# Four graph layers on one core: preparation moved into layer one, weights split before its loop, its last group moved into layer two

## The chip, the cores and the metric

One of the eight cores of a Trainium2 chip runs the kernel. The core has TensorE (PE, matrix multiply, with its weight loads listed apart as PEld), VectorE (DVE), ScalarE (ACT), GpSimd (POOL) and SyncE (SP), which here only issues DMAs. Each engine works through its own queue in order and waits on semaphores. The metric is the device time of one execution in microseconds, the median of the runs.

## The reference

The input x has 64 graphs of 128 nodes with 256 features each, adj is one 128 x 128 matrix of zeros and ones. Four layers follow on each other, each with a residual and with a layer normalisation and a ReLU ahead of it:

```python
h = relu(layernorm(x)); x = x + L0(h)   # layer one: attention over a graph
#   hw = h W;  s1 = hw a1, s2 = hw a2;  e = leaky_relu(s1 + s2^T) * adj
#   L0 = elu(softmax(e) hw + beta * hw)
h = relu(layernorm(x)); x = x + L1(h)   # layer two: adj h W1 + bias
h = relu(layernorm(x)); x = x + L2(h)   # layer three: gated unit, 3 steps,
#   weights w3, w4, w5 (256 x 512) and u3, u5 (256 x 256)
h = relu(layernorm(x)); x = x + L3(h)   # layer four: 8-head attention,
#   weights Wq, Wk, Wv, Wo
```

## The kernel before

The 64 graphs are taken in 16 groups of four (GB = 4, G = 16); x stays in SBUF for the whole run. There is no scheduler: the order of work is what each engine's program says, one program for each engine and layer, and the programs of the four layers are run on one after the other on each engine, with semaphores between engines. `over_groups` writes the first and last groups out and loops over those between.

**Preparation** is a block of its own (`prepare`, line 108). SP issues group 0 of x, adj, the vector a, W and beta and groups 1 to 3 of x; POOL writes the identity matrix; PE turns adj round once; DVE makes the mask of layer four and `wa`, the products of W and a. At the end of the block all engines meet, and only then does layer one begin.

**Layer one** (`layer0`, line 224). For a group g, PE turns the normalised tokens round (`turn_tokens`), makes two rows of scores (`token_rows`), the scores (`scores`, with two rows of contraction), the product with W (`project`), turns the probabilities round (`turn_probs`) and multiplies them with hw (`attend`). ACT takes the results out of PSUM and does the exponentials. DVE makes the leaky scores (L563), the mask (L567), the maxima (L571), `combine`, which writes u (L588), `elu` (L615), `residual` (L621) and the sums for two norms (L186, L196). POOL clips u at zero (`low`, L538), makes bhw = beta * hw (L522) and the factors of two norms, four small instructions each (L204 to L209). The body for g on each engine works on group g and prepares g + 1 to g + 4, so that the tensors pass from engine to engine several times for each group.

The weights of layers two to four come in on SP behind all of x. They are needed as a high and a low part. The five gated weights are summed on DVE in the bodies of groups 12 and 13, turned round on PE (`turn_weights`, L356) in the bodies of groups 14 and 15 and behind them, taken by ACT (the high part, L458), and DVE subtracts (the low part, L608). The five straight weights (Wq, Wk, Wv, Wo and W1) are copied by ACT (L453) in the bodies of groups 12 to 15, and POOL subtracts (L529) in those of 14 and 15. In the last two groups DVE clips u itself (L596), and ACT makes the last bhw (L487).

**Layer two** (`layer1`, line 704). PE multiplies a group with adj (`gather`, 16 records, L779; that of group 0 stands at the end of layer one, L394) and then with W1 (`project`, 24 products, L794). ACT takes the high part of y (L725), DVE the low part (L822), adds the result to x (L832, once POOL has added the bias, L764) and makes the sums of the next norm, and POOL makes its factors. PE's `gather(1)` waits for all gated weights, its `project(0)` for all straight weights and for all of u.

**Layers three and four** follow in the same manner; the change leaves their loops as they are.

Of the kernel before, what the change touches and what calls it, by code (L numbers as in the profile page):

```python
# [15 lines left out]
F32 = mybir.dt.float32  # L16
# [6 lines left out]
GB = 4  # L23
# [27 lines left out]
def over_groups(eng, body, peel=2):  # L51
# [6 lines left out]
    for g in range(G - peel, G):  # L58
        body(g, g % 2)
# [22 lines left out]
AfterLayer0 = namedtuple('AfterLayer0', 'norm x_ready u_ready gated_lo straight_lo bias3_ready')  # L82
# [23 lines left out]


def prepare(nc, t, c):

    with ExitStack() as ctx:  # L110
        sb = lambda n, s, d=F32: ctx.enter_context(nc.sbuf_tensor(n, s, d))
        sem = lambda n: ctx.enter_context(nc.semaphore(n))
        a_bc = sb("a_bc", [128, 2, D])
        wa_prod = sb("wa_prod", [128, 2, C, D])
        not_adj = sb("not_adj", [128, N])
        bank = ctx.enter_context(nc.psum_tensor("prep_bank", [128, 512], F32))
        adj_landed, w_landed, cleared, ident_ready, transposed, evacuated, mask_half, prod_ready, wa_ready = map(sem, (
            'adj_landed', 'w_landed', 'cleared', 'ident_ready', 'transposed', 'evacuated', 'mask_half', 'prod_ready',
            'wa_ready'))
        block = ctx.enter_context(nc.Block())  # L120

        @block.sync
        def _(sp):
            load_x(sp, t, c, 0)
            sp.dma_start(c.adj[:], t['adj']).then_inc(adj_landed, 16)
            sp.dma_start(a_bc[:].rearrange("p a b -> p (a b)"),
                         row_of(t['L0_gnn_a'].rearrange("n a -> (n a)"), 2 * D)).then_inc(w_landed, 16)
            sp.dma_start(c.W0[:], rows_of(t['L0_gnn_W'])).then_inc(w_landed, 16)
            sp.dma_start(c.beta[:], row_of(t['L0_gnn_beta'], 1)).then_inc(w_landed, 16)
            for g in range(1, AHEAD):  # L130
                load_x(sp, t, c, g)
# [1615 lines left out]
```

## Time and profile before

| | |
|---|---|
| median of 3 runs | 1457.73 us (1453.46 to 1459.32) |
| the profiled execution | 1458.98 us, span 1457.2 us |
| PE busy | 1397.3 us, 96% |
| DVE busy | 1075.0 us, 74% |
| ACT busy | 978.5 us, 67% |
| POOL busy | 467.6 us, 32% |

The times of the trace count from the first instruction of the span. The 1.8 us between the span and the profiled execution's time lie outside of it. Layer one's preparation runs until 11 us, its groups until 212 us, layer two until 286 us, and layers three and four take the rest. A busy share over the whole span says little here, since the four layers have different limits; the page is read stage by stage.

### The profile page before, as it was taken

How to read it: one execution, taken by the hardware profiler on the slowest of the kernel's cores; microseconds unless marked ns; L12 is line 12 of the kernel's file. 1: busy time of each engine (PE TensorE's matmuls, PEld its weight loads, DVE VectorE, ACT ScalarE, POOL GpSimd, SP SyncE). 2: the span in 40 equal slices, each digit the busy share in tenths (PEclk: the TensorE clock that was granted, in tenths of full speed). 3: DMA queues.
4: the chain of work that ended last, by engine and by line, in shares of the span. 5: the costliest groups of instructions: out<-in, count | busy, mean ns of one | idle time of the engine just before them, and what ended most of it. 6: DMA issues, size and time to landing. Idle time of an engine off the chain costs nothing.

```text
span 1457.2 us, 27811 instructions
## 1 busy us (share of the span) xinstructions
PE 1397.3 (96%) x9561; PEld 1186.5 (81%) x9561; DVE 1075.0 (74%) x2017; ACT 978.5 (67%) x1826; POOL 467.6 (32%) x494
## 2 busy tenths in 40 slices
PE   4999979999999999999999999999998999999997
PEld 2666669888888888888888888888887888888886
DVE  3799999856665766756766667667577898898895
ACT  4888876655665656656566555666557888888885
POOL 2599978700000100100100001001014665665664
PEclk9999989999999999999999999999998999999998
DMA  9100000000000000000000000000000000000000
GB/s 310 39 0 0 0 1 1 1 1 1 0 1 0 0 0 0 0 0 0 0 0 0 0 0 0 0 0 1 1 1 9 23 22 29 22 22 29 22 26 33
DMA packets 23087, 21.63 MB, mean 15 GB/s; under 512 B 3329, under 2 KB 22145, under 8 KB 23041
## 3 DMA queue, kind: packets, MB, share of 16 engines
q1 hardware_dynamic: 23040, 21.05, 4.4%
q8 instruction: 25, 0.41, 0.1%
q14 instruction: 22, 0.17, 0.0%
HBM read 12.66 MB, written 8.39 MB: 14 GB/s over the span
## 4 chain that ended last, share of the span: by engine, by line
PE 62%; issue 15%; POOL 12%; DVE 7%; ACT 2%; POOLq 0%; DVEq 0%; ACTq 0%
PE l_pR L975 18%; PE l_pH L975 18%; PE l_pZ L975 9%; POOL l_logit L1546 7%; PE l_pT L1017 6%; PE l_pT L985 3%; POOL x_stream L1558 2%; DVE l_stats L186 1%; DVE x_stream L832 1%; PE l_pW L320 1%; PE l_pT L1000 1%; POOL rstd L207 1%; PE l_pT L1379 1%; DVE l_yT_lo L822 1%; DVE l_u L588 1%
## 5 line engine op out<-in xcount | busy, mean ns | idle before, releaser
L204 POOL TENSOR_TENSOR l_ve<-l_mv,eps 128x4 f32<-128x4 f32 x32 | 15.9, 497 | 759.6 <-DVE l_mv L196 759.4
L1546 POOL TENSOR_TENSOR l_logit<-l_logit,l_top 128x512 f32<-128x512 f32 x128 | 132.0, 1042 | 68.7 <-DVE l_top L1591 60.9
L1186 DVE TENSOR_TENSOR l_aT_lo<-l_pT,l_aT_hi 128x512 fp32r<-128x512 f32 x94 | 63.6, 690 | 120.7 <-ACT l_aT_hi L1104 120.7
L1586 DVE TENSOR_TENSOR l_logit<-l_pS,mask 128x512 f32<-128x512 f32 x128 | 84.8, 683 | 43.3 <-PE l_pS L1365 43.2
L1194 DVE TENSOR_TENSOR l_d<-l_hv,l_hT 128x1024 f32<-128x1024 f32 x48 | 59.3, 1235 | 74.4 <-ACT l_hv L1114 74.0
L1114 ACT ACTIVATE l_hv<-l_pH,bh 128x512 f32<-128x512 f32 x96 | 66.2, 689 | 68.0 <-PE l_pH L975 68.0
L1120 ACT ACTIVATE l_hT_hi<-l_hT 128x512 fp32r<-128x512 f32 x64 | 39.5, 634 | 103.3 <-DVE l_hT L1202 103.3
L1489 ACT ACTIVATE l_prob<-l_logit 128x512 f32<-128x512 f32 x128 | 80.3, 631 | 29.5 <-POOL l_logit L1546 27.0
L1017 PEld LDWEIGHTS l_pT<-adjT,l_nat 128*128 128x128 f32 x752 | 90.0, 191 | 5.4 <-issue 2.9
L1104 ACT ACTIVATE l_aT_hi<-l_pT 128x512 fp32r<-128x512 f32 x94 | 54.2, 593 | 59.3 <-PE l_pT L1017 59.3
L1017 PE MATMUL l_pT<-adjT,l_nat 128*128 128x128 f32 x752 | 92.0, 275 | 0.0
L1483 ACT ACTIVATE l_probT<-l_pT 128x512 f32<-128x512 f32 x128 | 70.0, 602 | 29.3 <-PE l_pT L1379 29.2
L1140 ACT ACTIVATE l_r<-l_pR,br 128x512 f32<-128x512 f32 x96 | 62.0, 680 | 38.3 <-PE l_pR L975 37.3
L1591 DVE TENSOR_REDUCE l_top<-l_logit 128x4 f32<-128x512 f32 x128 | 83.8, 676 | 0.0
L1151 ACT ACTIVATE l_z<-l_z,bz 128x512 f32<-128x512 f32 x96 | 64.2, 717 | 24.6 <-DVE l_z L1229 22.1
L1216 DVE TENSOR_TENSOR l_rh<-l_r,l_hT 128x512 f32<-128x512 f32 x96 | 63.2, 686 | 23.3 <-ACT l_r L1140 23.3
L1222 DVE TENSOR_TENSOR l_rh_lo<-l_rh,l_rh_hi 128x512 fp32r<-128x512 f32 x96 | 62.0, 687 | 24.8 <-ACT l_rh_hi L1146 24.8
L1607 DVE TENSOR_REDUCE l_total<-l_prob 128x4 f32<-128x512 f32 x128 | 79.8, 676 | 0.1
L975 PE MATMUL l_pH<-l_rh_hi,u5T_hi 128*128 128x512 f32 x192 | 79.1, 412 | 0.0
L975 PE MATMUL l_pH<-l_aT_hi,w5T_hi 128*128 128x512 f32 x192 | 78.8, 410 | 0.0
L975 PE MATMUL l_pR<-l_hT_hi,u3T_hi 128*128 128x512 f32 x192 | 75.5, 393 | 3.2 <-DVE l_aT_lo L847 3.2
L1379 PE MATMUL l_pT<-ident,l_prob 128*128 128x128 f32 x512 | 70.7, 283 | 5.8 <-ACT l_prob L1489 2.7
(259 smaller groups left out, 4548.3 us busy)
## 6 DMA issues: line engine op xcount, KB each, us to landing
x_stream<-in_x SPq DMA_DIRECT2D x16, 512.0 KB, 8.6
out<-x_stream SPq DMA_DIRECT2D x32, 256.0 KB, 2.1
l_raw_w<-in_L_gnn_w_w SPq DMA_DIRECT2D x3, 512.0 KB, 7.4
l_raw_u<-in_L_gnn_u_w SPq DMA_DIRECT2D x2, 256.0 KB, 8.0
a_bc<-in_L_gnn_a SPq DMA_DIRECT2D x1, 256.0 KB, 4.4
W<-in_L_gnn_W SPq DMA_DIRECT2D x1, 256.0 KB, 4.9
l_L_gnn_Wq<-in_L_gnn_Wq SPq DMA_DIRECT2D x1, 256.0 KB, 7.3
l_L_gnn_Wk<-in_L_gnn_Wk SPq DMA_DIRECT2D x1, 256.0 KB, 6.9
```

The costliest lines, as they stand in the source:

```text
L975: ins = pe.matmul(out[:], weight[wi][:, k, co * 128:co * 128 + 128], moving[mi][:, k, :], start=first and n == 0, stop=last and n == len(t ...
L1017: last = pe.matmul(pT[k][:, b * N:b * N + N], nat[:, b, k * 128:k * 128 + 128], c.adjT[:], start=True, stop=True)
L1114: act.activation(hv[:, co, :], pH[co][:], ACT.Tanh, bias=c.bh[:, co:co + 1]).then_inc(hv_tanh, 1)
L1151: act.activation(z[:, co, :], z[:, co, :], ACT.Sigmoid, bias=c.bz[:, co:co + 1]).then_inc(z_sig, 1)
L1186: dve.tensor_tensor(aT[1][:, k, :], pT[k][:], aT[0][:, k, :].bitcast(F32), ALU.subtract).then_inc(a_lo_ready, 1)
L1379: last = pe.transpose(pT[r % 2][:, m * N:m * N + N], prob[p][:, r, m, :], c.ident[:])
L1483: act.activation(probT[:, r, :], pT[r % 2][:], ACT.Copy).then_inc(probT_ready, 1)
L1489: act.activation(flat(prob[p][:, r]), flat(logit[:, r]), ACT.Exp).then_inc(prob_ready, 1)
L1546: pool.tensor_tensor(logit[:, r], logit[:, r], bcast(top[:, r], N), ALU.subtract).then_inc(shifted, 1)
L1586: dve.tensor_tensor(logit[:, r], pS[r][:].rearrange("p (m n) -> p m n", n=N), bcast_mid(c.mask[:], M), ALU.add).then_inc(masked, 1)
L1591: dve.tensor_reduce(top[:, r], logit[:, r], AX.X, ALU.max).then_inc(top_ready, 1)
L1607: dve.tensor_reduce(total[:, r], prob[p][:, r], AX.X, ALU.add).then_inc(total_ready, 1)
```

## The change

There are three parts.

- The preparation is no block of its own any more: its instructions stand at the head of layer one's programs. DVE takes the sums of group 0 first and the mask and wa behind them. Ahead of the first tokens, PE turns the identity matrix round 54 times into a bank that nobody reads.
- The five gated weights come in ahead of x's group 4 and are summed, turned round and split before the loop; PE's body of group 0 waits for all five. W1 is split in the bodies of groups 1 and 2. Wq to Wo are copied by ACT in the first four bodies of layer two and subtracted by POOL in its last four. POOL does `low` for every group and bhw for every group.
- The loop of layer one ends with group 14 on PE, ACT and DVE. What is left of group 15 (turn_probs, attend, combine, elu, residual, its norm) and the elu, residual and norm of group 14 stand between the first instructions of layer two.

The diff, cut to its core:

```diff
@@ SP, layer one @@
-            for g in range(AHEAD, G):
+            load_x(sp, t, c, 0)
+            sp.dma_start(c.adj[:], t['adj']).then_inc(adj_landed, 16)
...
+            for g in range(1, AHEAD):
                 load_x(sp, t, c, g)
-            for k, w in [*w_raw.items(), *u_raw.items()]:
+            for k, w in [*u_raw.items(), *reversed(w_raw.items())]:
                 sp.dma_start(w[:], rows_of(t[f'L2_gnn_{k}_w'])).then_inc(gated_landed, 16)
-            for (k, _), raw in zip(straight, straight_raw):
+            for g in range(AHEAD, AHEAD + 4):
+                load_x(sp, t, c, g)
+            sp.dma_start(w1_raw[:], rows_of(t['L1_gnn_weight'])).then_inc(w1_landed, 16)
+            for g in range(AHEAD + 4, G):
+                load_x(sp, t, c, g)
...
@@ PE, layer one @@
+            def warm_up(count):
+                for _ in range(count):
+                    pe.transpose(pO[0][:, 0:N], c.ident[:], c.ident[:])
+            def turn_weights():
+                pe.wait_ge(adjT_ready, 1)
+                for n in range(len(gated)):
+                    pe.wait_ge(gated_landed, len(gated) * 16)
+                    if n >= 2:
+                        pe.wait_ge(sums_ready, (1, 2, 4)[n - 2])
+                    if n >= 3:
+                        pe.wait_ge(gated_lo, n - 2)
...
+                if isinstance(g, int) and g == 0:
+                    pe.wait_ge(gated_lo, len(gated))
-                turn_probs(g)
+                turn_probs(pe, g)
...
-                if isinstance(g, int) and g >= G - 2:
-                    turn_weights((0, 1) if g == G - 2 else (2, 3))
...
+            pe.wait_ge(ident_ready, 1)
+            warm_up(14)
+            turn_adjacency()
+            warm_up(40)
             turn_tokens(0, 0)
+            pe.wait_ge(wa_ready, 1)
             token_rows(0, 0)
             scores(0)
+            project(0, 0)
             turn_tokens(1, 1)
-            project(0, 0)
-            over_groups(pe, body)
-            turn_weights((4,))
+            turn_weights()
+            over_groups(pe, body, end=G - 1)
@@ ACT, layer one @@
+                elif g + 3 - G < 2:
+                    next_norm(g + 3 - G)
...
             norm(0, 0)
-            norm(1, 1)
             take_hT(0, 0)
             take_rows(0)
             take_scores(0)
+            norm(1, 1)
+            probs(0)
             take_hT(1, 1)
+            take_hw(0, 0)
             norm(2, 0)
-            take_hw(0, 0)
-            probs(0)
-            over_groups(act, body, peel=4)
+            take_weights()
+            over_groups(act, body, peel=4, end=G - 1)
@@ POOL, layer one: body(g, p) @@
-                if exists(g, G - 2):
+                pool.wait_ge(u_ready, g * GB + GB)
...
+                pool.tensor_scalar(low[:], u[:], 0.0, None, ALU.min).then_inc(low_ready, 1)
...
-                if exists(g + 1, G - 1):
+                if exists(g + 1):
                     scale_hw(g + 1, 1 - p)
-                if isinstance(g, int) and g >= G - 2:
-                    low_straight((0, 1, 2) if g == G - 2 else (3, 4))
+                if isinstance(g, int) and g == 2:
+                    pool.wait_ge(w1_hi, 1)
+                    pool.tensor_tensor(c.W1[1][:], w1_raw[:], c.W1[0][:].bitcast(F32), ALU.subtract
+                                       ).then_inc(w1_lo, 1)
...
@@ layer two, ACT @@
+                if isinstance(g, int) and g == 2:
+                    behind.elu_exp(act, G - 1)
...
+                if isinstance(g, int) and g < 4:
+                    behind.straight_highs(act, g)
...
             take_y(0, 0)
+            behind.take_probT(act, G - 1)
+            behind.elu_exp(act, G - 2)
@@ layer two, POOL @@
+                if isinstance(g, int) and g in (2, 4):
+                    norm_factors(pool, c, behind.norm, G - 3 + g // 2)
+                if isinstance(g, int) and g >= G - 4:
+                    behind.straight_lows(pool, g - G + 4)
@@ layer two, PE: project, and ahead of the loop @@
+                    pe.wait_ge(behind.w1_lo, 1)
                     pe.wait_ge(behind.bias3_ready, 1)
+                    pe.wait_ge(behind.hw_ready, G * 2)
+                if isinstance(g, int) and g == 1:
                     pe.wait_ge(behind.u_ready, G * GB)
...
+            gather(0, 0)
+            behind.fold_bv(pe)
+            behind.turn_probs(pe, G - 1)
+            behind.attend(pe, G - 1, 1)
             over_groups(pe, body)
@@ layer two, DVE @@
+                if isinstance(g, int) and g == 2:
+                    behind.elu(dve, G - 1)
+                if isinstance(g, int) and g in (0, 2):
+                    behind.residual(dve, G - 2 + g // 2)
...
+                if isinstance(g, int) and g in (1, 3):
+                    behind.out_statistics(dve, G - 2 + g // 2)
+            behind.invert_totals(dve, G - 1)
             take_y(0, 0)
-            over_groups(dve, body)
+            behind.fold_bias3(dve)
+            behind.elu(dve, G - 2)
+            behind.combine(dve, G - 1, 1)
+            over_groups(dve, body, peel=4)
```

What this does to the queues is shown at three places. The first is TensorE at the start of layer one, before (h is the normalised tokens, l_pT and y are PSUM banks that take the turned tokens and the scores, l_raw_u and l_raw_w the gated weights as they come in):

```order
L147 MATMUL prep_bank<-ident,adj 128x128
...
L297 MATMUL l_pT<-ident,h 128x128 x8
L305 MATMUL y<-l_hT,wa 2x512 x2
L313 MATMUL y<-l_rows_b,l_rows_a 128x128 x4
L297 MATMUL l_pT<-ident,h 128x128 x8
L320 MATMUL l_pW<-W,l_hT 128x256 x8
L305 MATMUL y<-l_hT,wa 2x512 x2
```

and TensorE at the same place now:

```order
L371 MATMUL l_pO<-ident 128x128 x14
L375 MATMUL l_pP<-ident,adj 128x128
L371 MATMUL l_pO<-ident 128x128 x40
L338 MATMUL y<-ident,h 128x128 x8
L346 MATMUL l_pS<-l_hT,wa 2x512 x2
L354 MATMUL l_pS<-l_rows_b,l_rows_a 128x128 x4
L363 MATMUL l_pW<-W,l_hT 128x256 x8
L338 MATMUL y<-ident,h 128x128 x8
L389 MATMUL l_pO<-ident,l_raw_u 128x128 x8
L389 MATMUL l_pP<-ident,l_raw_w 128x128 x4
L389 MATMUL l_pO<-ident,l_raw_w 128x128 x8
L346 MATMUL l_pS<-l_hT,wa 2x512 x2
```

The identity came ahead of the tokens, the product with W ahead of the second tokens, and five weights to turn (20 instructions) ahead of the rows of group 1.

The second place is VectorE from combine of group 14 on (l_u; l_low is the clipped u, l_yT_lo the low part of y), before:

```order
L596 TENSOR_SCALAR l_low<-l_u 128x1024
L186 BN_STATS l_out_stats<-x_stream 128x6 x4
L196 BN_AGGR l_out_mv<-l_out_stats 128x2 x4
L608 TENSOR_TENSOR u3T_lo<-l_pT,u3T_hi 128x512
L608 TENSOR_TENSOR u5T_lo<-l_pT,u5T_hi 128x512
L576 RECIPROCAL l_rtotal<-l_total 128x4
L615 SCALAR_TENSOR_TENSOR l_ex<-l_u,l_ex 128x1024
L621 SCALAR_TENSOR_TENSOR x_stream<-l_ex,x_stream 128x1024
L588 SCALAR_TENSOR_TENSOR l_u<-l_pO,l_rtotal,l_bhw 128x256 x4
```

and VectorE from the norm's sums of group 13 on now:

```order
L275 RECIPROCAL l_rtotal<-l_total 128x4
L808 TENSOR_TENSOR l_yT_lo<-y,l_yT_hi 128x512 x2
L250 TENSOR_TENSOR bias<-l_pW,bias 128x256
L292 SCALAR_TENSOR_TENSOR l_ex<-l_u,l_ex 128x1024
L284 SCALAR_TENSOR_TENSOR l_u<-l_pO,l_rtotal,l_bhw 128x256 x4
L808 TENSOR_TENSOR l_yT_lo<-l_pY,l_yT_hi 128x512 x2
L298 SCALAR_TENSOR_TENSOR x_stream<-l_ex,x_stream 128x1024
L822 TENSOR_TENSOR x_stream<-l_pZ,x_stream 128x512 x2
L127 BN_STATS l_stats<-x_stream 128x6 x4
```

The first y of layer two is taken ahead of elu of group 14 and combine of group 15, and the clips and the low parts of the weights are gone from here.

The third place is GpSimd around the same point, before (from bhw of group 14 on):

```order
L522 TENSOR_TENSOR l_bhw<-l_hw,beta 128x1024
L204 TENSOR_TENSOR l_out_ve<-l_out_mv,eps 128x4
L205 TENSOR_TENSOR l_out_neg<-l_out_mv,minus 128x4
L207 TENSOR_TENSOR rstd<-l_out_ve,power 128x4
L209 TENSOR_TENSOR nmr<-l_out_neg,rstd 128x4
L529 TENSOR_TENSOR wq_lo<-l_L_gnn_Wq,wq_hi 128x512
L529 TENSOR_TENSOR wk_lo<-l_L_gnn_Wk,wk_hi 128x512
L529 TENSOR_TENSOR wv_lo<-l_L_gnn_Wv,wv_hi 128x512
```

and GpSimd from low of group 14 on now:

```order
L530 TENSOR_SCALAR l_low<-l_u 128x1024
L523 TENSOR_TENSOR l_bhw<-l_hw,beta 128x1024
L145 TENSOR_TENSOR l_out_ve<-l_out_mv,eps 128x4
L146 TENSOR_TENSOR l_out_neg<-l_out_mv,minus 128x4
L148 TENSOR_TENSOR rstd<-l_out_ve,power 128x4
L150 TENSOR_TENSOR nmr<-l_out_neg,rstd 128x4
L530 TENSOR_SCALAR l_low<-l_u 128x1024
L736 TENSOR_TENSOR x_stream<-x_stream,bias 128x1024 x2
L145 TENSOR_TENSOR l_ve<-l_mv,eps 128x4
```

The clip of groups 14 and 15 and bhw of group 15 came onto POOL's queue, ahead of layer two's first bias; the straight weights left it for the end of layer two.

## Rows read from the trace of the kernel before

**Rows 1.** Stages: window, us, busy (count) PE PEld DVE ACT POOL, PEclk, DMA, GB/s.

```profile
0.00:34.08 34.08, 14.99 (x45) 9.67 (x45) 12.18 (x40) 12.45 (x22) 7.06 (x25) 1.00 0.94 305
179.53:212.30 32.77, 22.00 (x108) 17.35 (x108) 31.44 (x68) 23.17 (x53) 24.36 (x29) 0.79 0.00 1
212.30:286.00 73.70, 73.70 (x635) 73.70 (x633) 66.01 (x186) 47.95 (x92) 61.07 (x76) 1.00 0.00 0
```

**Rows 2.** Timeline of the start: start us, us, engine, line, operation, [idle before].

```profile
11.03 1.41 DVE L186 BATCH_NORM_STATS2 l_in_stats<-x_stream 128x6 f32<-128x256 f32 x4 [0.43 <-PEq L110]
14.81 4.15 ACT L404 ACTIVATE h<-x_stream,nmr,rstd 128x256 f32<-128x256 f32 x8 [9.50 <-POOL nmr L209]
```

**Rows 3.** DMA issues of the first 3 us: KB each, us to landing.

```profile
x_stream<-in_x SPq DMA_DIRECT2D x1, 512.0 KB, 3.5
```

**Rows 4.** Timeline of TensorE, start of layer one.

```profile
19.98 3.57 PE L305 MATMUL y<-l_hT,wa 128*2 128x512 f32 x4 [1.07 <-ACT l_hT L411]
25.07 2.07 PE L313 MATMUL y<-l_rows_b,l_rows_a 2*128 2x128 f32 x8 [1.52 <-ACT l_rows_b L417]
27.07 1.97 PE L297 MATMUL l_pT<-ident,h 128*128 128x128 f32 x8
28.83 5.32 PE L320 MATMUL l_pW<-W,l_hT 128*128 128x256 f32 x16
34.08 1.88 PE L305 MATMUL y<-l_hT,wa 128*2 128x512 f32 x4
37.70 1.15 PE L313 MATMUL y<-l_rows_b,l_rows_a 2*128 2x128 f32 x8 [0.27 <-ACT l_rows_b L417]
38.78 3.72 PE L320 MATMUL l_pW<-W,l_hT 128*128 128x256 f32 x16
```

**Rows 5.** Two stretches at the start of layer four, columns as in rows 1.

```profile
1104.50:1110.80 6.30, 5.86 (x48) 4.93 (x48) 4.93 (x9) 3.50 (x7) 0.29 (x1) 0.50 0.00 0
1110.90:1114.00 3.10, 2.69 (x42) 2.30 (x43) 2.50 (x5) 3.10 (x8) 2.80 (x4) 1.00 0.03 8
```

**Rows 6.** Timeline of TensorE, end of the first of those stretches.

```profile
1108.46 1.97 PE L1379 MATMUL l_pT<-ident,l_prob 128*128 128x128 f32 x8
```

**Rows 7.** Timeline of the weights' steps, end of layer one.

```profile
191.64 1.04 PE L356 MATMUL l_pW<-ident,l_raw_w 128*128 128x128 f32 x8
...
195.91 0.58 ACT L458 ACTIVATE w5T_hi<-l_pW 128x512 fp32r<-128x512 f32 x1
```

**Rows 8.** Timeline of GpSimd, end of layer one.

```profile
182.28 2.77 POOL L538 TENSOR_SCALAR l_low<-l_u 128x1024 f32<-128x1024 f32 x1 [1.73 <-DVE l_u L588]
185.02 1.90 POOL L522 TENSOR_TENSOR l_bhw<-l_hw,beta 128x1024 f32<-128x1024 f32 x1
...
197.66 1.27 POOL L529 TENSOR_TENSOR wo_lo<-l_L_gnn_Wo,wo_hi 128x512 fp32r<-128x512 f32 x1
```

**Rows 9.** Timeline of VectorE, end of layer one.

```profile
183.85 0.66 DVE L602 TENSOR_TENSOR l_raw_w<-l_raw_w 128x512 f32<-128x512 f32 x1
...
185.74 1.72 DVE L567 TENSOR_TENSOR l_e<-l_e,adj 128x512 f32<-128x512 f32 x1
187.38 1.21 DVE L615 SCALAR_TENSOR_TENSOR l_ex<-l_u,l_ex 128x1024 f32<-128x1024 f32 x1
...
190.25 1.65 DVE L588 SCALAR_TENSOR_TENSOR l_u<-l_pO,l_rtotal,l_bhw 128x256 f32<-128x256 f32 x4
```

**Rows 10.** Timeline of VectorE, layer two, one group.

```profile
232.59 1.29 DVE L822 TENSOR_TENSOR l_yT_lo<-l_pY,l_yT_hi 128x512 fp32r<-128x512 f32 x2
...
235.25 1.41 DVE L186 BATCH_NORM_STATS2 l_stats<-x_stream 128x6 f32 x4 [0.17 <-DVE x_stream L832]
...
237.13 1.25 DVE L822 TENSOR_TENSOR l_yT_lo<-y,l_yT_hi 128x512 fp32r<-128x512 f32 x2
```

**Rows 11.** Timeline of GpSimd, layer two: factors of one norm, a bias.

```profile
223.09 0.20 POOL L204 TENSOR_TENSOR l_ve<-l_mv,eps 128x4 f32<-128x4 f32 x1 [0.53 <-DVE l_mv L196]
...
225.04 2.39 POOL L764 TENSOR_TENSOR x_stream<-x_stream,bias 128x1024 f32 x1
```

More of the change, by code:

```diff
@@ L48, in settle, with over_groups @@
     eng.sem_inc(settled, 1)
-def over_groups(eng, body, peel=2):
+def over_groups(eng, body, peel=2, end=G):
     for g in range(peel):
@@ L57, in over_groups @@
             body(g + p, p)
-    for g in range(G - peel, G):
+    for g in range(G - peel, end):
         body(g, g % 2)
@@ new lines, in fold_bv, with fold_bias3 @@
+        def fold_bv(pe):
+            pe.wait_ge(straight_landed, 4 * 16)
+            pe.wait_ge(bv_wide_ready, C)
+            pe.wait_ge(hw_ready, G * 2)
+            for k in range(C):
+                last = pe.matmul(pW[0][:, 0:D], bv_wide[:, k, :], wo_raw[:, k, :], start=(k == 0),
+                                 stop=(k == C - 1))
+            last.then_inc(c.bv_out_ready, 1)
+        def fold_bias3(dve):
+            dve.wait_ge(biases_landed, biases * 16)
+            dve.wait_ge(c.bv_out_ready, 1)
+            dve.tensor_tensor(c.bias3[:], pW[0][:, 0:D], c.bias3[:], ALU.add).then_inc(bias3_ready, 1)
@@ new lines, in straight_lows, with invert_totals, combine @@
+        def straight_lows(pool, n):
+            _, raw, (hi, lo) = straight[1 + n]
+            pool.wait_ge(c.straight_hi, n + 1)
+            pool.tensor_tensor(lo[:], raw[:], hi[:].bitcast(F32), ALU.subtract).then_inc(c.straight_lo, 1)
+        def invert_totals(dve, g):
+            dve.wait_ge(prob_ready, g * GB + GB)
+            need(dve, u_ready, g * GB)
+            dve.reciprocal(rtotal[:], total[:]).then_inc(rtotal_ready, 1)
+        def combine(dve, g, p):
+            dve.wait_ge(rtotal_ready, g + 1)
+            dve.wait_ge(bhw_ready, g + 1)
+            need(dve, low_ready, g)
+            need(dve, elu_ready, g)
+            for b in range(GB):
+                dve.wait_ge(o_ready, g * 2 + b // 2 + 1)
+                dve.scalar_tensor_tensor(u[:, b, :], pO[b // 2][:, (b % 2) * D:(b % 2) * D + D],
+                                         rtotal[:, b:b + 1], bhw[p][:, b, :], ALU.mult, ALU.add
+                                         ).then_inc(u_ready, 1)
@@ L280, in sync_program @@
+            for k, raw, _ in straight[1:]:
                 sp.dma_start(raw[:], rows_of(t[k])).then_inc(straight_landed, 16)
@@ new lines, in body @@
+                if isinstance(g, int) and g == G - 3:
+                    pool.wait_ge(biases_landed, biases * 16)
+                    for out, one, other in ((c.bz, 'w3_b', 'u3_b'), (c.br, 'w4_b', 'u3_b'), (c.bh, 'w5_b', 'u5_b')):
+                        pool.tensor_tensor(out[:], b_raw[one][:], b_raw[other][:], ALU.add).then_inc(biases_ready, 1)
+                if not isinstance(g, int) or 0 < g < G - 1:
+                    norm_factors(pool, c, norm_out, g - 1)
+            pool.memset(c.ident[:], 0.0).then_inc(cleared, 1)
```

363 lines of the change are left out of this document (139 added, 224 removed).

## The prediction

> **What bounds the kernel now.** I read the stages first, then the timelines of the two stretches that the change touches. All times below are microseconds of the profiled execution, counted from the span's start. Up to 34.1, TensorE is busy for 15.0 only [rows 1]: the start is a chain in which one group is passed from engine to engine. It begins at 11.03, when VectorE takes the first sums; the operation ahead of them is not a transfer but the end of the preparation block [rows 2], although x's first group landed 3.5 after its issue in the first microsecond, at about 4.3 [rows 3]. At the other end of layer one, from 179.5 to 212.3, TensorE works for 22.0 of 32.8, at a mean granted clock of 0.79, while VectorE is busy for 31.4 [rows 1]: this boundary is VectorE's. In layer two TensorE has no pause (73.7 of 73.7), but VectorE fills 66.0 and GpSimd 61.1 of them [rows 1]. One VectorE body there takes 4.54, from 232.59 to 237.13 [rows 10], against 73.7 / 16 = 4.6 on TensorE. So whatever comes on top of VectorE's queue in layer two soon stops TensorE. From 286 on nothing is changed; I leave that stretch as it is. The kernel's first half is thus worth little: the two stretches together last 67 of 1457.
>
> **The start.** Before, the chain from the first sums to the score rows of group 1 ran from 11.03 to 34.08 [rows 2, 4], that is 23.05.
> - It starts at 4.3 now: 6.7 less. The mask and wa, which VectorE does next, come (an estimate) ahead of the rows that want them, at about 12.
> - The identity run. Norm of group 0 ends 14.81 - 11.03 + 4.15 / 2 = 5.85 after the first sums [rows 2], so the tokens can be turned at 10.2. Nothing in the trace is 54 idle turns in a row; the nearest rows are eight turns in 1.97 at the lower of TensorE's two levels (1.2 GHz) and in 1.04 at the higher (2.4 GHz) [rows 4, 7]. From about 1.6 on (an estimate: GpSimd writes the identity first), 55 of them (adjacency included) end at 8.8 if all run fast and at 15.1 if all run slow. Raised half way, they end at about 11, hardly later than the tokens. Does turning raise the clock? At the end of a stretch at 0.50 TensorE did eight turns, and behind them the granted clock was 1.00 [rows 5, 6]. Against it: from 25.07 scores and turns followed without a pause, and the product at 28.83 still began slowly, 5.32 against 3.72 [rows 4]; but those scores contract over two rows only. I take it as raised, and keep both ends.
> - At the higher level the chain loses 3.57 - 1.88 for the rows, 2.07 - 1.15 for the scores, 5.32 - 3.72 for the product and twice 0.9 for the tokens: 6.0 [rows 4, 7]. Score rows of group 1 could thus come at 34.1 - 6.7 - 6.0 = 21.4.
> - The weights now stand in that place. ACT copies the tokens and hw (1.1 each, two copies of about 0.55), norms group 2 (2.07) and only then takes the weights. TensorE turns three of five at once and waits with the fourth for VectorE's first subtraction. From the end of the tokens: 1.1 + 1.1 + 2.1 on ACT, a copy 0.6, a subtraction 0.7 (as the sum of the same size [rows 9]), turn four 0.5, and turn five: 6.3 with the hand-overs [rows 2, 7]. So 27.7: a gain of 6.4. The weights' DMAs (2 MB at the 305 GB/s of rows 1, behind x's first four groups) land near 17, ahead of the sums; x's later groups land long before their bodies.
> - TensorE stands still for about 4 in that wait and for two shorter ones before. A stretch with pauses was followed by a lower clock at the boundary [rows 1]; here it costs about half of some 7 us at the lower level, 3.4 (between 0 and 5).
>
> Start: -6.4 + 3.4 = **-3.0** (-6.4 to +3.5, the latter if the clock isn't raised).
>
> **The loop of layer one** keeps its order. W1's low part puts 1.27 [rows 8] on GpSimd in the body of group 2: between 0 and 1.5 if a lock on VectorE comes with it; I take **+0.5**, since GpSimd waits for u in most bodies. The sums and straight copies leave the bodies of groups 12 to 15. They gain nothing there: VectorE's sum at 183.85 ran in the shadow of GpSimd's low (182.28 to 185.05), and the mask behind it then waited for bhw (185.02 to 186.92) anyway [rows 8, 9].
>
> **The boundary.** Until u of group 14 is done, at 190.25 + 1.65 = 191.9 [rows 9], both kernels run alike. TensorE could then begin layer two's first project some 15 earlier than at 212.3. But VectorE's queue sets the pace; I walk it from 191.9, in the times of before.
> - Sums of group 13 (2.0), y of group 0 (1.3) and the bias fold end at 195.8. Elu of group 14 meets bhw of group 15, which was ACT's and now follows low on GpSimd: 191.95 + 2.77 + 1.90 = 196.65 [rows 8]. The mask at 185.74 ended only 0.54 after bhw, 1.72 long [rows 8, 9]: such an operation waits for bhw to end. So elu ends at 197.85, combine of 15 at 199.55, y of group 1 at 200.85, residual of 14 at 202.1 (1.2 like elu).
> - Then the add of group 0 needs GpSimd's bias, which stands behind low of group 15: 199.7 + 2.77 + 2.39 = 204.9 [rows 8, 11]. **VectorE waits 2.8**, and the body of group 0 ends at 208.2.
> - Bodies 1 to 3: three times 4.54 [rows 10], plus two norms' sums (2.0 each) and elu and residual of 15 (2.5), plus 0.7 for hand-overs: 20.8. Body 4 starts at 229.0 instead of 232.59: **3.6 gained**.
> - The 11 bodies from there run at 4.54 instead of TensorE's 4.6: 0.7 more.
> - In groups 12 to 15 GpSimd has four straight subtractions of 1.27 [rows 8]. Its own cycle is 1.95 + 2.39 = 4.34 [rows 11], 0.2 shorter than VectorE's, and it is about 1.4 ahead. Three subtractions stand ahead of a bias that VectorE wants: 3.8 - 1.4 - 0.4 = **2.0 lost**.
>
> Boundary: -3.6 - 0.7 + 2.0 = **-2.3** (from -8 if GpSimd's queue doesn't bind, to +1 if its subtractions are drawn out by locks). Low clock at TensorE there costs nothing while it waits for VectorE. ACT's four copies (0.6 each) fit its pauses, 47.95 of 73.7 being busy [rows 1].
>
> A rule to weigh: elementwise operations of VectorE with both inputs in SBUF wait for bhw [rows 8, 9], but the sum at 183.85 was as short as ever, 0.66, in the middle of GpSimd's low. The Trainium skill, "SBUF — State Buffer", section "SBUF: two separate sides", says that a VectorE operation with two SBUF inputs and a GpSimd operation that reads SBUF shut each other out, whoever starts first; by that, low would block too, and residual of 14 would end at 203.7 instead of 202.1, bias and body 1.2 later. By the row it doesn't.
>
> **The sum.** -3.0 + 0.5 - 2.3 = -4.8 on the profiled 1458.98: 1454.2. The profiled execution lies 1.25 above the median of the runs, 1457.73, so the forecast for the median is **1453** (0.33% less). Its own range is 1449 to 1457.
>
> **Rivals** (as medians).
> - *GpSimd's queue doesn't bind.* Then the waits of 2.8 (bias of group 0), 0.8 (bhw) and 2.0 (subtractions) are gone: 1447.3. For it: GpSimd is busy for 61 of 74 only [rows 1], and its spans are rough. Against: its order is fixed, and each step stands in a row.
> - *The identity doesn't raise the clock.* Tokens then come at 13.7 (55 turns at the 0.22 that lie between 27.07 and 28.83) instead of 10.7, and rows, scores and tokens run slowly: 3.0 + 1.7 + 0.9 + 0.9 = 6.5 lost. The time is 1459.5. Rows 4 speak for it, rows 5 and 6 against.
> - *Slower: the wait for the weights leaves TensorE at 1.2 GHz through the body of group 0.* Rows, tokens, scores and product then take 1.7 + 0.9 + 0.9 + 3.7 and the turned probabilities 0.5 more, 7.7, on top of the case before, less the 3.4 that are booked: 1463.8. It decides the sign from about 5 us of slow work beyond what I booked. If the next body is slow too, another 8 come on top: 1472. For it: four pauses stand in a row at the start. Against: the project of before raised the clock within itself [rows 4].
> - *Low blocks two-input operations* (the mechanism weighed above): 1.2 + 0.4 more, 1454.6.
>
> **How the numbers follow.** Chances: forecast 0.38, GpSimd not binding 0.25, clock not raised 0.17, slow body 0.12, low blocking 0.08. A measurement of this kernel can tell about 0.5%, 7.3 us, from no change. Below 1450.4 lie most of the first rival and a fifth of the forecast: faster 0.33. Above 1465 lies the upper half of the slow body and little else: slower 0.09. Within: 0.58. The range leaves out the far halves of the first rival and of the slow body: 1446 to 1463.
>
> **What would show it.** In the profile after: the first sums near 4.3 and the tokens at 10 to 11; eight turned tokens in about 1.0 instead of 1.97 (clock raised); score rows of group 1 at 28 to 31. At the boundary: a wait of VectorE's add for GpSimd's bias of 2 to 3, project of group 0 some 15 earlier than 212.3 less the start's gain, and TensorE waiting for the low part of y in groups 2 to 5. At the end of layer two: waits for the bias in groups 14 and 15. Wrong would be: no such waits on GpSimd; a loop of layer one that changes its pace; or a changed length behind layer two.

## The result: 1455.07 us against 1458.49, and the profile after

| | before | after |
|---|---|---|
| median of 11 runs each | 1458.49 us | 1455.07 us (1452.44 to 1456.65) |
| ratio, 95% interval | | 0.9979 [0.9969, 0.9989] |
| profiled span | 1457.2 us | 1454.3 us |
| PE busy | 1397.3 us | 1405.3 us |

The forecast was 4.8 us less; the median fell by 3.4, the profiled span by 2.9. I measure the gain in five places, by rows that both profiles have. TensorE before, start of the product of group 15, of layer three and of layer four (the product of group 1, at 38.78, stands in [rows 4]):

```profile
184.02 3.72 PE L320 MATMUL l_pW<-W,l_hT 128*128 128x256 f32 x16
...
289.43 0.77 PE L975 MATMUL l_pR<-l_hT_hi,u3T_hi 128*128 128x512 f32 x1 [3.17 <-DVE l_aT_lo L847]
...
1100.23 1.62 PE L1319 MATMUL l_pT<-ident,l_xn 128*128 128x128 f32 x8 [2.65 <-ACT l_xn L1462]
```

TensorE after, at the same places:

```profile
36.06 3.72 PE L363 MATMUL l_pW<-W,l_hT 128*128 128x256 f32 x16
...
182.06 3.72 PE L363 MATMUL l_pW<-W,l_hT 128*128 128x256 f32 x16
...
284.91 0.77 PE L971 MATMUL l_pR<-l_hT_hi,u3T_hi 128*128 128x512 f32 x1 [5.39 <-DVE l_aT_lo L843]
...
1095.35 1.54 PE L1318 MATMUL l_pT<-ident,l_xn 128*128 128x128 f32 x6 [2.65 <-ACT l_xn L1461]
```

The differences of these starts, and what is left to the end of the span, give the places:

| place | before | after | measured | forecast |
|---|---|---|---|---|
| start, to the product of group 1 | 38.78 | 36.06 | -2.72 | -3.0 |
| loop, to the product of group 15 | 145.24 | 146.00 | +0.76 | +0.5 |
| boundary and layer two, to layer three | 105.41 | 102.85 | -2.56 | -2.3 |
| layer three | 810.80 | 810.44 | -0.36 | 0 |
| layer four, to the end | 356.97 | 358.95 | +1.98 | 0 |

Up to layer three the sum is -4.52 against a forecast of -4.8. Then 2.0 are given back in layer four, where nothing was changed. These places are those of one execution of each kernel; the 11 executions of the changed kernel have spans from 1449.6 (granted clock 0.987) to 1454.9 (0.982), and the profiled one is 1454.3 (0.982).

TensorE's start after (it answers to [rows 4]):

```profile
1.53 3.25 PE L371 MATMUL l_pO<-ident 128*128 128x128 f32 x14 [1.53 <-POOL ident L550]
...
4.78 5.35 PE L371 MATMUL l_pO<-ident 128*128 128x128 f32 x40
10.33 1.09 PE L338 MATMUL y<-ident,h 128*128 128x128 f32 x8 [0.20 <-ACT h L425]
12.26 1.88 PE L346 MATMUL l_pS<-l_hT,wa 128*2 128x512 f32 x4 [0.83 <-ACT l_hT L432]
15.66 1.15 PE L354 MATMUL l_pS<-l_rows_b,l_rows_a 2*128 2x128 f32 x8 [1.52 <-ACT l_rows_b L438]
16.74 5.37 PE L363 MATMUL l_pW<-W,l_hT 128*128 128x256 f32 x16
...
27.94 1.94 PE L389 MATMUL l_pO<-ident,l_raw_w 128*128 128x128 f32 x8 [3.65 <-DVE u3T_lo L584]
29.81 3.57 PE L346 MATMUL l_pS<-l_hT,wa 128*2 128x512 f32 x4
```

The first 14 turns take 0.23 each, the next 40 only 0.134: the identity brought TensorE to the higher level, and tokens, rows and scores of group 0 are short. The product at 16.74 is not: behind two pauses (0.83 and 1.52) it takes 5.37, about as before (5.32). Then comes the wait for the weights, 3.65, and the rows behind it are slow too.

VectorE and GpSimd at the boundary after:

```profile
198.56 1.22 DVE L298 SCALAR_TENSOR_TENSOR x_stream<-l_ex,x_stream 128x1024 f32<-128x1024 f32 x1
202.85 1.29 DVE L822 TENSOR_TENSOR x_stream<-l_pZ,x_stream 128x512 f32<-128x512 f32 x2 [3.07 <-POOL x_stream L736]
...
206.15 1.26 DVE L808 TENSOR_TENSOR l_yT_lo<-y,l_yT_hi 128x512 fp32r<-128x512 f32 x2
...
226.18 1.29 DVE L808 TENSOR_TENSOR l_yT_lo<-l_pY,l_yT_hi 128x512 fp32r<-128x512 f32 x2
...
272.39 1.26 DVE L808 TENSOR_TENSOR l_yT_lo<-l_pY,l_yT_hi 128x512 fp32r<-128x512 f32 x2
...
278.95 1.29 DVE L822 TENSOR_TENSOR x_stream<-l_pZ,x_stream 128x512 f32<-128x512 f32 x2 [1.82 <-POOL x_stream L736]
```

```profile
197.66 2.78 POOL L530 TENSOR_SCALAR l_low<-l_u 128x1024 f32<-128x1024 f32 x1 [0.51 <-DVE l_u L284]
200.40 4.73 POOL L736 TENSOR_TENSOR x_stream<-x_stream,bias 128x1024 f32<-128x1024 f32 x2
```

The two waits on GpSimd's bias are there: 3.07 in group 0, behind the clip of group 15, and 1.82 in group 15, behind the straight subtractions.

The loop has one slow product in both kernels, but not in the same group. Before, that of group 4, and after, that of group 6:

```profile
69.43 5.41 PE L320 MATMUL l_pW<-W,l_hT 128*128 128x256 f32 x16
```

```profile
88.13 5.41 PE L363 MATMUL l_pW<-W,l_hT 128*128 128x256 f32 x16
```

### The profile page after: what moved, and what is told of

It is laid out like the page before. It is cut to its first block, busy times and chain, and to the rows that moved or that the text cites. A ratio compares the mean times of both kernels' runs of the same rounds, so it can differ in the third digit from the quotient of the medians.

```text
span 1454.3 us, 27825 instructions
## 1 busy us (share of the span) xinstructions
PE 1405.3 (97%) x9615; PEld 1195.6 (82%) x9615; DVE 1071.9 (74%) x2015; ACT 977.8 (67%) x1825; POOL 473.8 (33%) x497
## 4 chain that ended last, share of the span: by engine, by line
PE 62%; issue 15%; POOL 14%; DVE 6%; ACT 3%; POOLq 0%; DVEq 0%; DMA 0%; ACTq 0%
PE l_pR L971 18%; PE l_pH L971 18%; PE l_pZ L971 9%; POOL l_logit L1545 7%; PE l_pT L1013 6%; PE l_pT L981 3%; POOL x_stream L1557 2%; PE l_pW L363 1%; POOL rstd L148 1%; POOL l_low L530 1%; PE l_pT L996 1%; DVE l_stats L127 1%; DVE x_stream L822 1%; PE l_pS L346 1%; DVE l_u L284 1%
```

## The experiments

Each starts from the changed kernel. Line numbers in rows of an experiment are those of its own kernel. The table holds the same five places for all of them, from one profile each; the median and "ratio", which is to the kernel before on the same chip, are of all runs.

| kernel | start | loop | boundary | layer 3 | layer 4 | median | ratio, 95% interval |
|---|---|---|---|---|---|---|---|
| e1_no_identity | 37.70 | 144.97 | 102.76 | 810.18 | 356.69 | 1456.22 | 0.9988 [0.9978, 0.9999] |
| e8_longer_identity | 37.09 | 145.00 | 102.82 | 810.58 | 356.81 | 1455.86 | 0.9992 [0.9982, 1.0001] |
| e5_fill | 32.42 | 144.99 | 102.79 | 810.54 | 359.36 | 1448.19 | 0.9948 [0.9935, 0.9961] |
| e4_weights_before_norm | 31.84 | 144.53 | 102.76 | 810.47 | 359.00 | 1449.41 | 0.9948 [0.9935, 0.9961] |
| e6_unwoven | 36.81 | 144.96 | 108.21 | 809.55 | 357.97 | 1457.84 | 0.9992 [0.9982, 1.0002] |
| e2_bias_first | 36.88 | 145.93 | 101.02 | 809.61 | 355.56 | 1450.52 | 0.9939 [0.9925, 0.9953] |
| e3_lows_in_gaps | 35.26 | 144.55 | 100.85 | 809.70 | 355.54 | 1448.15 | 0.9927 [0.9914, 0.9941] |
| e11_changed_again | 36.28 | 145.99 | 102.81 | 810.50 | 359.02 | 1453.75 | 0.9966 [0.9953, 0.9978] |
| e10_end_fill | 35.28 | 144.60 | 102.83 | 810.42 | 355.27 | 1450.80 | 0.9945 [0.9931, 0.9959] |
| e7_all | 30.55 | 147.04 | 99.53 | 809.62 | 356.76 | 1444.68 | 0.9921 [0.9909, 0.9933] |
| e9_all_and_end | 30.64 | 146.07 | 100.41 | 809.93 | 355.75 | 1443.23 | 0.9889 [0.9873, 0.9906] |

How far a place moves without an edit can be read from it. The boundary takes 102.76 to 102.85 in the seven profiles that leave it as it is (the changed kernel's among them). The start takes 35.26 to 36.88 in the six whose start is word for word the same (the changed kernel, e2, e3, e6, e10, e11), and layer four 355.54 to 359.36 where it wasn't edited. A difference of 1 or 2 in these two places, or in a median, is therefore no proof of an edit's effect; the rows have to show it.

### The start: what the identity does

```diff
-            warm_up(14)
             turn_adjacency()
-            warm_up(40)
```

> The changed kernel without the 54 turns of the identity ahead of the first tokens; all else the same. My theory (they raise the clock): tokens of group 0 are turned in 1.97 instead of 1.09, score rows take 3.57 instead of 1.88, scores 2.07 instead of 1.15, so that everything behind comes some 3.5 later; score rows of group 1 then begin at 33 instead of 29.81. Perhaps 1.7 come back, since TensorE may then be fast in those rows. Time 1457 to 1459. Rival (the work itself raises the clock, the identity is idle work): tokens and rows as fast as now, 1455.

TensorE at the start of that kernel:

```profile
10.40 1.97 PE L338 MATMUL y<-ident,h 128*128 128x128 f32 x8 [5.42 <-ACT h L423]
13.15 3.57 PE L346 MATMUL l_pS<-l_hT,wa 128*2 128x512 f32 x4 [0.78 <-ACT l_hT L430]
18.24 1.15 PE L354 MATMUL l_pS<-l_rows_b,l_rows_a 2*128 2x128 f32 x8 [1.52 <-ACT l_rows_b L436]
19.33 5.41 PE L363 MATMUL l_pW<-W,l_hT 128*128 128x256 f32 x16
...
32.18 2.91 PE L346 MATMUL l_pS<-l_hT,wa 128*2 128x512 f32 x4
```

Tokens and rows are slow, the scores are not: 2.6 are lost up to the product, not 3.5, and by the product of group 1 it is 1.64 (37.70 against 36.06), since the rows of group 1 are slow for a shorter time. So the identity raises the clock, and that is worth 1.6 against the changed kernel's profile, 0.8 to 2.4 against the six with its start. The median, 1456.22, is 1.2 above the changed kernel's, below the 1457 to 1459 that I expected; the intervals don't part the two.

A longer run of it:

```diff
-            warm_up(40)
+            warm_up(64)
```

> The changed kernel with 64 turns of the identity behind the adjacency instead of 40: 24 more, 0.134 each, so that the tokens of group 0 are turned at 13.5 instead of 10.33, and everything behind comes 3.2 later, unchanged in itself. Theory A (the time is the sum of the places): 3.2 more, 1458.3. Theory B (where TensorE's low clock falls in the loop, at the two later boundaries and at the end depends on when a stretch begins, and that is worth some us by itself): the stretches behind layer two, 1169.4 in the changed kernel, differ by 1 or more, and the time is anything from 1455 to 1460.

The tokens came 2.57 later (12.90; a turn took 0.129 on the mean), but the product of group 0 took 3.72, behind pauses as long as in the changed kernel (0.83 and 1.53), and the product of group 1 came only 1.03 later. So the length of the pauses alone doesn't settle the level. Whether it is the longer run ahead of them or the moment at which they fall, no run parts. Loop and layer four, whose instructions are the same, were 1.0 and 2.1 shorter than in the first profile of the changed kernel. So a delay of 1.03 ended in a span that is 2.0 shorter (1452.3), while the medians lie 0.8 apart. Theory A fell: nothing came 3.2 later behind the product, neither in the profile nor in the median. Theory B has what it asked for, 1167.39 behind layer two instead of 1169.39.

Identity in the pauses besides (the last piece stands in `turn_weights`):

```diff
             turn_tokens(0, 0)
+            warm_up(6)
...
             token_rows(0, 0)
+            warm_up(10)
             scores(0)
...
+                    if n == 3:
+                        pe.wait_ge(lrelu_ready, 1)
+                        warm_up(24, pS)
```

> The changed kernel with more turns of the identity in TensorE's pauses at the start: 6 behind the tokens of group 0, 10 behind its score rows, 24 ahead of the fourth weight. My theory (the pauses there bring TensorE to 1.2 GHz, and only there does it cost): the product of group 0 takes 3.72 instead of 5.37, the rows of group 1 take 1.88 instead of 3.57, and the product of group 1 begins at 33 instead of 36.06; time 3 less, 1452, with up to 2 either way for where the low clock falls later. Rival (the identity's turns don't hold the clock, or fall in the way of the work): 5.37 and 3.57 stay, the product of group 1 begins at 36 to 37.

```profile
12.50 1.88 PE L346 MATMUL l_pS<-l_hT,wa 128*2 128x512 f32 x4 [0.18 <-ACT l_hT L437]
14.31 1.31 PE L371 MATMUL l_pO<-ident 128*128 128x128 f32 x10
15.90 1.15 PE L354 MATMUL l_pS<-l_rows_b,l_rows_a 2*128 2x128 f32 x8 [0.28 <-ACT l_rows_b L443]
16.99 3.72 PE L363 MATMUL l_pW<-W,l_hT 128*128 128x256 f32 x16
...
22.73 2.78 PE L371 MATMUL l_pS<-ident 128*128 128x128 f32 x24
26.69 1.31 PE L392 MATMUL l_pO<-ident,l_raw_w 128*128 128x128 f32 x8 [1.18 <-DVE u3T_lo L589]
27.94 1.88 PE L346 MATMUL l_pS<-l_hT,wa 128*2 128x512 f32 x4
```

This is TensorE, at the places shown of the changed kernel. The product takes 3.72 instead of 5.37, the rows 1.88 instead of 3.57, and the product of group 1 begins 3.64 earlier (2.8 to 4.5 against the six profiles). With the pauses filled (0.18 and 0.28 instead of 0.83 and 1.52, 1.18 instead of 3.65) the clock stayed up; as they were, they cost what the prediction had counted as gained on the product. The median came to 1448.19, where I expected 1452; the five executions lie at 1447.9 to 1448.2 and at 1451.6 to 1451.9, the profiled one at 1451.9.

The wait for the weights, on ACT:

```diff
-            norm(2, 0)
-            take_weights()
+            take_weights((0, 1, 2))
+            norm(2, 0)
+            take_weights((3, 4))
```

> The changed kernel with ACT taking the first three turned weights ahead of the norm of group 2 instead of behind it. My theory (TensorE's wait of 3.65 ahead of the fourth weight is ACT's order: the norm, 2.08, stands ahead of the copies): the first subtraction of VectorE begins at about 25.1 instead of 27.11, the fourth weight is turned at 26, score rows of group 1 begin at 27.7 instead of 29.81, and the product of group 1 at 34 instead of 36.06. Time 2 less, 1453; where the low clock falls behind layer one adds up to 2 either way. Rival (the wait is for something else, the sums of the weights or their landing; or the tokens of group 2 come later and take it back): the product of group 1 within 0.7 of 36.06.

```profile
26.20 1.23 PE L389 MATMUL l_pO<-ident,l_raw_w 128*128 128x128 f32 x8 [1.71 <-DVE u3T_lo L585]
27.36 1.88 PE L346 MATMUL l_pS<-l_hT,wa 128*2 128x512 f32 x4
...
31.84 3.72 PE L363 MATMUL l_pW<-W,l_hT 128*128 128x256 f32 x16
```

VectorE's first subtraction began at 25.36, and TensorE's wait fell from 3.65 to 1.71. The rows came 2.45 earlier and the product of group 1 4.22 (3.4 to 5.0 against the six), twice what I expected: with the shorter wait the rows were fast as well (1.88). The norm of 2.08 that stood ahead of the copies cost 4.2 at the start, more than the whole change gained there. The median was 1449.41, where I expected 1453.

### The boundary: what the weaving does, and what GpSimd's order costs

First the third part of the change taken back:

```diff
-            over_groups(pe, body, end=G - 1)
+            over_groups(pe, body)
...
-            over_groups(dve, body, peel=PEEL, end=G - 1)
+            over_groups(dve, body, peel=PEEL)
+            elu(dve, G - 1)
+            residual(dve, G - 1)
+            out_statistics(dve, G - 1)
...
-            behind.elu(dve, G - 2)
-            behind.combine(dve, G - 1, 1)
```

> The changed kernel without its third part: the loop of layer one runs to group 15 on all engines, and elu, residual and norm of groups 14 and 15 stand at its end, ahead of layer two; weights and clips stay where the change put them. Theory A (VectorE's queue sets the boundary, and what counts is the work that left it: two clips, three low parts of weights and four sums): VectorE starts layer two later, but without the 6.5 of elu, residual and sums in its first four bodies and without the wait of 3.07; the low part of y of group 5 comes within 1.5 of the present 226.18, and the time is 1454 to 1457. Theory B (TensorE's early start of layer two brings the gain of 4.45 at the boundary): it is lost, 1459 to 1460.

VectorE there:

```profile
193.44 1.82 DVE L292 SCALAR_TENSOR_TENSOR l_ex<-l_u,l_ex 128x1024 f32<-128x1024 f32 x1 [2.18 <-ACT l_ex L260]
...
202.57 1.23 DVE L292 SCALAR_TENSOR_TENSOR l_ex<-l_u,l_ex 128x1024 f32<-128x1024 f32 x1 [2.25 <-ACT l_ex L260]
...
211.81 0.69 DVE L815 TENSOR_TENSOR x_stream<-l_pZ,x_stream 128x512 f32<-128x512 f32 x1 [1.91 <-PE l_pZ L774]
214.31 0.69 DVE L815 TENSOR_TENSOR x_stream<-l_pZ,x_stream 128x512 f32<-128x512 f32 x1 [1.80 <-PE l_pZ L774]
```

My theory A fell: the low part of y of group 5 came at 231.13, not within 1.5 of 226.18. From the product of group 15 to layer three it took 108.21: 5.36 more than woven, and 2.80 more than before the change. Theory B's loss of 4.45 is there, and more; the median, 1457.84, lies between the two theories' times. VectorE does wait without the weaving: twice for the chain from u over GpSimd's clip and ACT's exponential (2.18, 2.25), and twice for TensorE's first slow products (1.91, 1.80), 0.41 each and not 0.28 behind a pause of 6.83. So what left VectorE's queue did not shorten the boundary without the weaving, which puts other work where these waits are. How the 5.36 divides between VectorE's waits and TensorE's slow products I have not separated.

GpSimd's order at the first bias (the last piece stands in layer two's body, behind the bias):

```diff
-            over_groups(pool, body, peel=PEEL)
+            over_groups(pool, body, peel=PEEL, end=G - 1)
...
+                if isinstance(g, int) and g == 0:
+                    behind.clip_low(pool, G - 1)
```

> The changed kernel with GpSimd's clip of group 15 moved behind the bias of group 0. My theory (GpSimd's fixed order binds VectorE here): VectorE's add of group 0, which waited 3.07 and began at 202.85, begins at about 199.8 behind a bias that ends at 199.5; the low part of y of group 5 comes 2.5 to 3 earlier than 226.18, and the time falls by as much, to about 1452.3. Rival (VectorE has the next wait at once, for bias of group 1 behind the clip, or for TensorE): nothing or under 1 is left of it, 1454 to 1455.

VectorE, and under it GpSimd:

```profile
199.31 2.02 DVE L304 SCALAR_TENSOR_TENSOR x_stream<-l_ex,x_stream 128x1024 f32<-128x1024 f32 x1
201.25 1.27 DVE L827 TENSOR_TENSOR x_stream<-l_pZ,x_stream 128x512 f32<-128x512 f32 x2
...
206.32 1.29 DVE L827 TENSOR_TENSOR x_stream<-l_pZ,x_stream 128x512 f32<-128x512 f32 x2 [0.53 <-POOL x_stream L739]
```

```profile
197.86 2.38 POOL L739 TENSOR_TENSOR x_stream<-x_stream,bias 128x1024 f32<-128x1024 f32 x1
200.22 3.74 POOL L276 TENSOR_SCALAR l_low<-l_u 128x1024 f32<-128x1024 f32 x1
```

The wait is gone, and the boundary is 1.83 shorter, not 2.5 to 3. Residual of 14 now meets the bias and takes 2.02 instead of 1.22, the clip takes 3.74 instead of 2.78, and so the second bias is 0.53 late. The median is 4.55 below the changed kernel's; what goes beyond the boundary stands in layers three and four, 0.8 and 3.4 shorter in the profile, where the instructions are the same.

The straight subtractions in GpSimd's pauses:

```diff
-                if isinstance(g, int) and g >= G - 4:
-                    behind.straight_lows(pool, g - G + 4)
                 if isinstance(g, int) and g in (2, 4):
+                    behind.straight_lows(pool, g - 2)
+                    behind.straight_lows(pool, g - 1)
```

> The changed kernel with the four straight subtractions taken from GpSimd's last four bodies of layer two to its bodies 2 and 4, two in each, where it stood idle for 2.29 and 2.31. My theory: the wait of VectorE's add of group 15 (1.82) and the pause of 0.85 on TensorE at the end are gone, and nothing comes in their place, since only 0.3 of 2.54 sticks out of each gap: layer two is 2.0 shorter, 1453.0. Rival (the wait at the end was not for these subtractions, or it moves to the norm factors of groups 14 and 1): under 0.7 is gained, 1454.4 or more.

GpSimd, and under it VectorE's add of group 15:

```profile
208.10 1.29 POOL L270 TENSOR_TENSOR wq_lo<-l_L_gnn_Wq,wq_hi 128x512 fp32r<-128x512 f32 x1
```

```profile
274.75 1.25 DVE L822 TENSOR_TENSOR x_stream<-l_pZ,x_stream 128x512 f32<-128x512 f32 x2
```

No add of VectorE waits for a bias at the end any more, and the boundary is 2.00 shorter, as expected. The short pause of TensorE at the end stayed, though (0.82 at 271.59, put down to its own issue), so that was not GpSimd's doing. Here too the median fell by more, 6.9: in the profile the loop (1.45), layer three (0.74) and layer four (3.41) are shorter, where the instructions are the same.

### The end: where the rest went

The same kernel profiled again:

> The changed kernel once more, as a second profile of the same program. If the place of the low clock is settled by the program alone, the stretches are the same as in the first profile: one slow product in the loop of layer one at 88, 358.95 from the first turned tokens of layer four to the end. If it differs from one execution to the next, the slow product stands elsewhere or is missing, and the end takes 355.5 to 359.4 as in the other kernels; the work around them keeps its lengths.

Each place is within 0.22 of the first profile, and the slow product stands at 88.34 again. So the low clock fell on the same rows in both profiles that I have of this program; between programs that differ only far ahead it doesn't. That the program alone settles the place is not shown by this: both profiled executions are at a granted clock of 0.982, and of the seven executions of this set four are at 0.986 or 0.987, with spans 3.4 to 5.0 shorter than the profiled one's. TensorE at the end, before:

```profile
1437.65 0.66 PE L1418 MATMUL l_pT<-ident,l_wide 128*128 128x128 f32 x4
...
1446.27 1.08 PE L1407 MATMUL l_pO<-l_probT,v 128*32 128x128 f32 x32
```

and of the changed kernel (first profile):

```profile
1432.86 0.66 PE L1417 MATMUL l_pT<-ident,l_wide 128*128 128x128 f32 x4
...
1437.71 1.94 PE L1378 MATMUL l_pT<-ident,l_prob 128*128 128x128 f32 x8 [1.70 <-ACT l_probT L1482]
...
1439.66 0.41 PE L1389 MATMUL l_pW<-wo_hi,l_oT_lo 128*128 128x256 f32 x1
...
1442.14 1.70 PE L1406 MATMUL l_pO<-l_probT,v 128*32 128x128 f32 x32
```

From the first turned tokens of layer four to the row of `l_wide` it took 337.42 before and 337.51 now; from there to the end 19.55 and 21.44. So 1.9 of the 2.0 lie in this last stretch. Both kernels have the same three pauses in it (1.42, 1.70, 3.52), but the granted clock over its last 22.5 is 0.68 now, and was 0.80 over 20.6 before. Identity into these pauses:

```diff
+                if not nxt:
+                    keep_warm(10)
                 probabilities(U, e, (0, 1))
...
+                else:
+                    keep_warm(12)
                 probabilities(U, e, (2, 3))
...
+            keep_warm(26)
             project_outputs(2 * G - 1)
```

> The changed kernel with nothing but the identity turned round in TensorE's last three pauses of layer four (10, 12 and 26 turns). My theory (the changed kernel gave back part of its gain at the end, where its low clock fell on the last products: 358.95 from the first turned tokens of layer four to the end, against 356.97 before): it takes 355.5 or less, the last products of Wo take 0.28 each instead of 0.41, and the time is 3 less, 1452. Rival (the length of the end has another cause): 357 or more, 1454 to 1456.

```profile
1435.58 1.11 PE L1378 MATMUL l_pT<-ident,l_prob 128*128 128x128 f32 x8 [0.39 <-ACT l_probT L1492]
...
1436.65 0.28 PE L1389 MATMUL l_pW<-wo_hi,l_oT_lo 128*128 128x256 f32 x1
...
1438.06 1.08 PE L1406 MATMUL l_pO<-l_probT,v 128*32 128x128 f32 x32
```

Layer four takes 355.27 instead of 359.0, and the median is 2.95 below that of the changed kernel in the same set of runs (1450.80 against 1453.75). That the 2.0 given back are low clock on the last products is what the rows say: 0.41 and 0.28 for the same product, 1.70 and 1.08 for the other. That the identity held the clock is not shown. In e2 and e3, whose end is unedited and has the same three pauses, the products behind the second pause took 0.28 as well and layer four 355.56 and 355.54. Only the last five products of all are faster in e10 than there (0.28 instead of some 0.4), and layer four is 0.3 shorter than theirs. And 2.2 of what this profile is shorter than the changed kernel's stand in the start and the loop, which are word for word the same.

### Together

The four edits e2, e3, e4 and e5:

> The changed kernel with four edits together: GpSimd's clip of group 15 behind the first bias, the straight subtractions in GpSimd's two pauses, the first three weights taken ahead of the norm of group 2, the identity in TensorE's pauses at the start. My theory (four separate waits in three places): the product of group 1 begins at 31 to 32 instead of 36.06, and from the product of group 15 to the first step of layer three it takes 99.0 instead of 102.85; in the sum 8 less than the changed kernel, 1447, with up to 3 either way for where the low clock falls. Rival (the two edits on GpSimd take the same slack, and so do the two at the start): half of it, 1451.

The product of group 1 began at 30.55, the boundary took 99.53; the median was 1444.68, within the 1447 and up to 3 either way that I expected. The two at the start overlap (5.5 of 4.2 + 3.6), the two on GpSimd less (3.3 of 3.8 here, 2.4 in the next profile). With the identity at the end as well:

> The four edits together, and besides the identity turned round in TensorE's last three pauses of layer four (10, 12 and 26 turns). My theory (the end of layer four is longer where TensorE falls to 1.2 GHz in those pauses): from the first turned tokens of layer four to the end of the span it takes 355.5 or less instead of 356.8, and the time is 1443, 1 to 2 below the four edits alone. Rival (the turns fall in the way of the last products, or the clock falls all the same): 1445 or more.

1443.23, as expected, and 355.75 in layer four: 1.0 less than the four alone, but not the 355.5 or less of my theory, and e2 and e3 got there without the turns. This is the fastest: 0.9889 of the kernel before, against 0.9979 for the change.

## Why the prediction was right, and where not

**The size**: 1453 was forecast and 1455.07 measured; of the 4.8 forecast, 3.4 came. Both lie within 0.5% of before.

**The start** (-3.0, measured -2.72) came out by luck, through two misses that cancel. Up to the rows of group 1 the chain gained 4.27 and not 6.4 (29.81, not 27.7): the product's 1.6 of the 6.0 for the higher clock didn't come, as the clock fell again in two short pauses, and the weights' step took 7.0 instead of 6.3, from the end of the second tokens (22.8, where the weights' turns begin) to the rows. My 6.3 was also added up wrong: its parts make 6.6 before any hand-over. Behind the rows 1.55 was lost and not the 3.4 that I charged; the rows there were slow, by 1.69, and little else. Read as the price of all three pauses, the 3.4 had the right size (1.65 on the product and 1.69 on the rows) and the wrong place.

**The loop** (+0.5, measured +0.76) came out by luck too. W1's low part took 2.25 and not 1.27, which is Wo's price; W1's own was 2.25 before as well. But the 0.76 goes with the place of the low clock. The same loop took 145.9 to 146.0 where its slow product was that of group 6 (the changed kernel, e2, e11), 144.96 to 145.00 where it was that of group 4 as before (e1, e5, e6, e8), and 144.53 to 144.60 without one (e3, e4, e10). With the slow product where it was before, the loop is thus some 0.25 shorter, not 0.5 longer.

**The boundary** (-2.3, measured -2.56). Set 1.96 later, the start of group 15's product in both, body 0 ends at 208.11, and I had walked 208.2; its wait for the bias was 3.07, not 2.8. Bodies 1 to 3 took 20.03 instead of 20.8; the 0.7 for hand-overs didn't come. So 4.45 was gained by then and not 3.6. From there the low part of y takes ten steps, from 226.18 to 272.39: 0.17 gained and not 0.7, since the steps are 4.62 on the mean and not 4.54. I had read one step of before as the pace; there steps of about 4.54 and 4.77 alternate, 4.64 on the mean. From 272.39 to layer three it took 12.52 instead of 10.46: 2.06 lost, against 2.0 for the subtractions. Here the mechanism was as walked, waits and places, and e2 and e3 confirm it; the misses of 0.85 and 0.5 partly cancel.

**Behind layer two** I had written that nothing changes, and left it at 0. That is the term that failed: +1.6 in the profile, -0.36 in layer three and +1.98 in layer four. The instructions are the same; in layer four it is their clock that isn't. How much of it the median has, no run shows.

**The rivals.** GpSimd not binding: the rows, e2 and e3 refute it; the waits that it denied were worth 1.8 and 2.0. Identity without effect: refuted by the rows and by e1. TensorE slow behind the wait: true of the rows alone, not of the body. Low blocking VectorE: in the changed kernel residual of 14 ran in 1.22 inside the clip (198.56 in 197.66 to 200.44), so a running clip didn't hold it back. In e2, where residual was first, the clip was drawn out by 0.96. By the rule of the Trainium skill that the prediction weighed ("SBUF — State Buffer", section "SBUF: two separate sides"), whichever of two such operations starts first shuts the other out. The trace disagrees with it where the clip was first, and agrees where residual was.

## What to carry to other kernels

Follow a gain place by place to the end of the span: here 4.5 was won by layer three, and in the profiled execution 1.6 of it lost in stretches whose code nobody touched. Measure too how far a place moves where nothing was edited, before a difference there is put down to an edit. Where a chain of short products has pauses, price TensorE's level behind each pause, not only the pause; at the start, idle turns in the pauses were worth more (3.6) than a run of them ahead (1.6). Work that is moved to an engine with time to spare costs nothing only if it stands behind what another engine waits for: two changes of order on GpSimd brought 1.8 and 2.0 without removing an instruction.

## What I had not expected of the hardware

Layers three and four together took between 1165.2 and 1169.9 in the profiles of programs whose instructions there are the same, while two profiles of one program, both at 0.982, agreed within 0.13. Between the kernel before and the changed one, the level of 1.2 GHz on the last products makes the difference in layer four, as the rows at the end show; for the 1.2 by which layer three differs that wasn't tried. The low clock can thus move the time by some us where nothing was edited, from one program to another, and by the spans of one program (1449.6 to 1454.9) from one execution to another. I can't say what fixes the place: e3 and e10 have the start of the changed kernel word for word, and yet their rows of group 1 were slow for a shorter time (2.6 instead of 3.57). That stays open.
